# Two Flamingo layers on one core: x loaded by batch with scores a batch ahead in the first attention, the second attention written out for 8 batches with value products by pairs of units, gather and add in place of the last block

## The chip, the core and the metric

The kernel is one program for one core of a Trainium2 chip. Five engines work from their own instruction streams and wait for one another through semaphores: PE multiplies matrices (TensorE), DVE (VectorE), ACT (ScalarE) and POOL (GpSimd) work on rows and tiles, and SP issues transfers. The metric is the time of one execution on the device, in microseconds (us); less is better.

## The reference, cut to what matters

```python
# x: 8 x 256 x 512 float32 (2048 rows of 512), ctx the same shape, two gates per layer
x = x + tanh(g_xattn[0]) * attention0(layernorm(x), ctx)
x = x + tanh(g_ffn[0])   * mixture0(layernorm(x))
x = x + tanh(g_xattn[1]) * attention1(layernorm(x), mask, ctx)
x = x + tanh(g_ffn[1])   * mixture1(layernorm(x))

# attention0, per batch: a 512 x 512 softmax over the rows of q'k
scaled = einsum('bsd,bse->bde', q, k) / sqrt(512);  attn = softmax(scaled, axis=1)
out = einsum('bde,bse->bsd', attn, v)                  # k = v = ctx
# mixture0: 64 experts, the best 6 for each row, and one shared SwiGLU
# attention1: 32 heads of 16, rotary tables on q and k; one masked softmax over the row's own
#   batch, one over ctx times tanh(gate); both value products are added; then @ Wo
# mixture1: 8 experts, the best 2 for each row, softmax of their logits as weights
gate_up = einsum('th,ehj->etj', h, gate_up_proj) + bias;  gate, up = even and odd columns, clipped
expert_out = einsum('eti,eih->eth', (up + 1) * gate * sigmoid(1.702 * gate), down_proj) + down_bias
out = einsum('te,eth->th', scores, expert_out)
```

## The kernel before, in words

x stands on the chip in `t.x` as 16 tiles of 128 rows; a batch is two tiles (ST = 2). The work is a row of blocks, and each block ends with a barrier of all engines (its rows carry L100). The order inside a block is the order in which the code of each engine is written, with semaphores between the engines; no scheduler and no table moves anything.

`load_constants` loads small tables and all of x in one transfer (`g_x<-in_x`) and ends when x is there. `layer0_attention` takes statistics of all 16 tiles on DVE (L113, L116), the inverse deviations on POOL (L125, L126), and then works in a loop over batches: PE makes four blocks of scores (`a_score`, L291, 16 matmul records), DVE their maxima, ACT their exponentials, DVE the scaled ctx (`a_cts`, L241), PE the outputs (`a_out`, L300, 16 records), and DVE adds them to x (L248). ACT also issues transfers that zero the slots of the first mixture (`zero_slots`), two per batch here. `route_and_share` then begins with the statistics of all tiles again (the same helper, L113 to L126, here with the names `r_stats`), and after it transposes normalised tiles for the router (L307, then L575).

`experts` (first mixture, 468 to 1450 us) is not touched by the change.

`layer1_attention` works in units, 32 a batch: four heads of one group and one tile of 128 queries. A unit's step on PE is: scores (`q_score`, L1500), the transposes of an earlier unit's probabilities (`q_tps`, L307), the value products of a still earlier unit (`q_ot`, L1529: two of the four key blocks in one step, two in the next), and a piece of the next batch's preparation (`piece`: transposes of x, projections L1410, value projections L1420). ACT takes four exponentials a unit (L1248), copies half of the transposes (L1232), copies each finished group of `q_ot` (`q_ots`, L1240), and copies parts of the preparation (L1176, L1189); DVE does the masked maxima and the other half of the copies (L1369); POOL multiplies the probabilities by their norms (L1127) and turns the queries and keys. The parts of the preparation stand in `PARTS`: the projected queries and keys of x and the keys of ctx, in halves. Their results go out to `split` in memory in a high and a low float part and come back in another layout (`q_qs`, `q_ks`). Every engine runs batch 0, then a loop `Fori(1, B - 1)` over batches 1 to 6 (L1541 on PE), then the last batch.

`route1` makes the second mixture's routing: which rows go to which job. A job is up to 384 rows of one expert; there are 15 of 18 possible jobs here, of 1 to 3 tiles. The number of jobs is data, so the engines step over the other three by branches. `experts1` scatters the 16 tiles of normalised rows, twice, into the `jobs` part of `expert_slots` (POOL, L1895, 32 indirect transfers), adds the gated down bias to x (L1952), and goes through the jobs: transposes, gate and up products (L2028), the middle on DVE and ACT, down products (L2038), a copy to `x_eo` (DVE, L1997), and a transfer back to the job's slots (ACT, L1929). `combine_and_store` then gathers for each of the 2048 rows its two results (POOL, L2088, 32 indirect transfers to `y_y`), multiplies and adds (DVE, L2100), and writes x out (SP, L2110).

Of the kernel before, what the change touches and what calls it, by code (L numbers as in the profile page):

```python
# [12 lines left out]
P = 128  # L13
# [29 lines left out]
MJ = (T + JC - 1) // JC  # L43
LIMIT, ALPHA = 7.0, 1.702
# [88 lines left out]
def load_constants(nc, t, d):  # L133

    with ExitStack() as ctx:
# [6 lines left out]
        def _(sp):  # L142
# [5 lines left out]
            sp.dma_start(t.x[:, :, :], d["x"].rearrange("b (t p) d -> p (b t) d", p=P)).then_inc(const_in, 16)  # L148
            sp.wait_ge(const_in, 96)
# [6 lines left out]
        @block.scalar  # L156
        def _(act):
            act.wait_ge(const_in, 96)
            act.activation(t.gates[:, :], raw[:, :], ACT.Tanh)
# [8 lines left out]
def layer0_attention(nc, t, d):  # L168
# [3 lines left out]
    with ExitStack() as ctx:  # L172
# [6 lines left out]
        stats6 = ph.sb("stats6", [P, TT, 6])  # L179
        nmax = ph.sb("nmax", [P, DC])  # L180
# [5 lines left out]
        ctx_in = [ph.sem(f"ctx_in{p}") for p in range(2)]  # L186
        stats_ready, rstd_ready, q_ready, score_ready, bias_ready, prob_ready = ph.sems(
            "stats_ready rstd_ready q_ready score_ready bias_ready prob_ready")
        ctx_scaled, out_ready, x_added, batch_done, dve_step, pool_step, zero_ready = ph.sems(
            "ctx_scaled out_ready x_added batch_done dve_step pool_step zero_ready")  # L190
        block = ctx.enter_context(nc.Block())

        @block.sync
        def _(sp):
            with sp.Fori(0, B // 2) as j:
                for p in range(2):
                    b = 2 * j + p

                    sp.wait_ge(batch_done, b + 1)
                    sp.dma_start(cn[p][:, :, :], d["ctx"][ds(b, 1), :, :].rearrange("o (t p) d -> p (o t) d", p=P)).then_inc(ctx_in[p], 16)  # L200
                    sp.dma_start(ct[p][:, :, :], d["ctx_t"][ds(b, 1), :, :].rearrange("o (c p) s -> p (o c) s", p=P)).then_inc(ctx_in[p], 16)

        @block.gpsimd
        def _(pool):
            pool.sem_inc(batch_done, 2)
            pool.memset(t.zero[:, :], 0.0).then_inc(zero_ready, 1)

            pool.wait_ge(stats_ready, 1)
            row_rstd(pool, Serial(pool, pool_step, 0, 2), t)
            pool.sem_inc(rstd_ready, 1)  # L210

        @block.vector
        def _(dve):
            row_stats(dve, Serial(dve, dve_step, 0, ROW_STATS), t, stats6)
            dve.sem_inc(stats_ready, 1)
            dve.wait_ge(rstd_ready, 1)
            steps = 2 * DC
# [1998 lines left out]
```

## Time and profile before

| | us |
|---|---|
| runs | 3195.67, 3202.9, 3204.38 |
| median | 3202.9 |
| the profiled execution's own time | 3198.75 |
| its span in the profile | 3197.0 |
| PE busy | 2769.8 (87%) |
| DVE, ACT, POOL busy | 1246.3, 1041.4, 1108.3 |
| attention0 / route_and_share / experts | 17.8 to 159.7 / 160.4 to 467 / 468 to 1450 |
| attention1 / route1 / experts1 / combine_and_store | 1450.8 to 2528.8 / 2529.7 to 2604.7 / 2605.6 to 3141.5 / 3142.3 to 3196 |

The span is the part that the profiler's records cover; 1.75 us of the execution's own time lie outside it. Busy time is the sum over instructions; an engine that waits is not busy. PEclk in the views is the clock that PE was granted, 1.00 being 2.4 GHz and 0.50 being 1.2 GHz.

### The profile page before, as it was taken

To read this page: it belongs to the slowest core of one execution; us is meant where nothing else is said; L and a number is where in the kernel's file an instruction comes from. 1 tells how busy PE (TensorE), PEld (TensorE's weight loads), DVE (VectorE), ACT (ScalarE), POOL (GpSimd) and SP (SyncE) were. 2 spreads that over 40 slices of the span, in tenths; PEclk is the share of its full clock that TensorE was granted. 3 is DMA by queue.
4 is the path that set the end of the run, shared out by engine and by line. 5 is a ranking of instruction groups with operands and counts; after the bars stand their busy time and mean duration, and the time that the engine had idled before them with its cause. 6 is when DMAs were issued, how large, how long until landed. Compare 5 with 4: busy or idle time off the path is not lost. (4 is left out here: it accounts for less than half of the span.)

```text
span 3197.0 us, 54090 instructions
## 1 busy us (share of the span) xinstructions
PE 2769.8 (87%) x15206; PEld 1865.0 (58%) x15207; DVE 1246.3 (39%) x3878; ACT 1041.4 (33%) x3134; POOL 1108.3 (35%) x1555
## 2 busy tenths in 40 slices
PE   5879989999999999994899889889898677998881
PEld 2354437877777777773666656566565444555550
DVE  4442111111111111111676666666667642333323
ACT  1120001111111111111777667667678411121110
POOL 0024702323232223222666566565565431000004
PEclk9979999999999999997999999999999858999995
DMA  5497616777777777766254252441523033344335
GB/s 222 175 391 300 245 63 197 241 226 230 222 226 223 212 210 230 225 168 178 68 143 106 46 137 65 99 118 33 137 69 72 2 144 130 122 168 162 125 116 162
DMA packets 209863, 511.99 MB, mean 160 GB/s; under 512 B 24616, under 2 KB 67880, under 8 KB 199392
## 3 DMA queue, kind: packets, MB, share of 16 engines
q1 hardware_dynamic: 151424, 361.13, 35.3%
q0 software_dynamic: 33392, 81.19, 10.3%
q10 hardware_dynamic: 24816, 67.02, 5.9%
q8 instruction: 92, 1.51, 0.2%
q14 instruction: 139, 1.14, 0.1%
HBM read 327.04 MB, written 182.22 MB: 159 GB/s over the span
## 5 line engine op out<-in xcount | busy, mean ns | idle before, releaser
L1127 POOL TENSOR_SCALAR q_prob<-q_prob,q_norm 128x256 f32<-128x256 f32 x1024 | 492.6, 499 | 410.1 <-DVE q_norm L1361 410.1
L708 POOL DMA_INDIRECT rows_added<-e_eo,e_back x129 | 200.3, 1553 | 746.5 <-DVE e_eo L808 706.2
L866 PE MATMUL e_po<-e_wd,e_h 128*128 128x512 f32 (+1 forms) x774 | 343.6, 593 | 1.8 <-issue 1.3
L307 PE MATMUL q_tps<-g_ident,q_prob 128*128 128x128 f32 x2048 | 288.5, 286 | 44.1 <-POOL q_prob L1127 43.1
L851 PE MATMUL e_pg<-e_xt,e_wg 128*128 128x224 f32 (+6 forms) x1536 | 311.1, 345 | 6.8 <-DVE e_h L802 3.8
L854 PE MATMUL e_pu<-e_xt,e_wu 128*128 128x224 f32 (+6 forms) x1536 | 310.6, 345 | 0.0
L745 ACT ACTIVATE e_sg<-e_pg 128x192 f32<-128x192 f32 (+6 forms) x192 | 66.3, 347 | 715.8 <-PE e_pg L851 532.0
L851 PEld LDWEIGHTS e_pg<-e_xt,e_wg 128*128 128x128 f32 (+1 forms) x1536 | 267.1, 181 | 51.0 <-issue 35.2
L1346 DVE CUSTOM_DVE_ANT_0 q_masked<-q_score,q_mask 128x256 f32<-128x256 f32 x512 | 196.2, 420 | 258.3 <-PE q_score L1500 205.1
L307 PEld LDWEIGHTS q_tps<-g_ident,q_prob 128*128 128x128 f32 x2048 | 227.8, 145 | 111.6 <-POOL q_prob L1127 69.2
L1248 ACT ACTIVATE q_prob<-q_masked,q_ntop 128x256 f32<-128x256 f32 x512 | 256.6, 502 | 69.9 <-DVE q_ntop L1359 69.1
L854 PEld LDWEIGHTS e_pu<-e_xt,e_wu 128*128 128x128 f32 (+1 forms) x1536 | 266.9, 182 | 14.1 <-issue 1.3
L866 PEld LDWEIGHTS e_po<-e_wd,e_h 128*128 128x128 f32 (+1 forms) x774 | 141.9, 190 | 157.8 <-issue 156.8
L1248 ACT ACTIVATE q_prob<-q_score,q_ntop 128x256 f32<-128x256 f32 x512 | 232.1, 456 | 0.0
L802 DVE TENSOR_TENSOR e_h<-e_sg,e_pu 128x192 f32<-128x192 f32 (+6 forms) x192 | 72.0, 376 | 404.2 <-PE e_pu L854 380.4
L1232 ACT ACTIVATE q_probt<-q_tps 128x512 f32<-128x512 f32 x256 | 152.2, 594 | 187.2 <-PE q_tps L307 186.9
L1529 PE MATMUL q_ot<-q_probt,q_vv 128*32 128x128 f32 x4096 | 169.5, 284 | 39.3 <-ACT q_ots L1240 39.0
L1369 DVE COPY q_probt<-q_tps 128x512 f32<-128x512 f32 x256 | 174.5, 682 | 3.3 <-PE q_tps L307 3.0
L1348 DVE TENSOR_REDUCE q_top<-q_score 128x2 f32<-128x512 f32 x256 | 175.4, 685 | 0.0
L2028 PE MATMUL x_pg<-x_xt,x_wgu 128*128 128x384 f32 (+2 forms) x480 | 147.2, 454 | 31.1 <-DVE x_up L1970 30.3
L2081 POOL TENSOR_SCALAR y_addr_f<-v_addr 128x128 f32<-128x128 f32 x1 | 0.5, 536 | 493.9 <-ACTq L2070 493.9
L1500 PE MATMUL q_score<-q_ks,q_qs 64*128 64x512 f32 x512 | 132.6, 515 | 42.3 <-issue 27.4
(247 smaller groups left out, 3962.3 us busy)
## 6 DMA issues: line engine op xcount, KB each, us to landing
e_wg<-in_w_gate SPq DMA_DIRECT2D x64, 704.0 KB, 4.2
e_wu<-in_w_up SPq DMA_DIRECT2D x64, 704.0 KB, 6.5
expert_slots<-z_zero SPq DMA_DIRECT2D x32, 1160.0 KB, 30.0
e_xs<-expert_slots ACTq DMA_DIRECT2D x63, 580.0 KB, 7.3
e_wd<-in_w_down SPq DMA_DIRECT2D x128, 256.0 KB, 8.0
q_ks<-split SPq DMA_DIRECT2D x128, 256.0 KB, 8.1
x_wgu<-in_gate_up SPq DMA_DIRECT2D x15, 2048.0 KB, 8.9
split<-q_high SPq DMA_DIRECT2D x80, 256.0 KB, 2.6
```

The source lines that it names most:

```text
L307: mm = pe.transpose(psum[:, c * P:(c + 1) * P], src[:, c * P:(c + 1) * P], t.ident[:, :])
L708: pool.indirect_dma_start(out=d["y"], out_offset=bass.IndirectOffsetOnAxis(ap=back[p][:, s:s + 1], axis=0), in_=eo[p][:, s, :], in_offset= ...
L851: mm = pe.matmul(pg[q][0:m, 0:w], wg[p][:, c, f:f + m], xt[p][:, c, 0:w], start=(c == 0), stop=(c == DC - 1))
L854: mm = pe.matmul(pu[q][0:m, 0:w], wu[p][:, c, f:f + m], xt[p][:, c, 0:w], start=(c == 0), stop=(c == DC - 1))
L866: mm = pe.matmul(po[(CT * p + s) % 2][:, :], h[p][0:m, k, s * P:(s + 1) * P], wd[p][0:m, k, :], start=(k == 0), stop=(k == NF - 1))
L1127: pool.tensor_scalar(half, half, norm[u % 2][:, k:k + 1], 1.0, ALU.mult, ALU.mult).then_inc(prob_ready, 1)
L1232: act.activation(probt[v // 2 % 2][:, 2 * pr + 1, :, :], tps[:, 1, :].rearrange("p (n q) -> p n q", q=P), ACT.Copy).then_inc(probt1_ready, 1)
L1248: act.activation(prob[i % NP][:, k % 2, (k // 2) * S:(k // 2 + 1) * S], src, ACT.Exp, bias=ntop[i % 2][:, k:k + 1], accum_out=total[i % 2] ...
L1346: step.later(dve.tensor_tensor_reduce(out=masked[:, i % 2, k, :], in0=score[i % 2][:, k, 0:S], in1=mask[:, s, :], scale=1.0, scalar=FMIN, ...
L1348: step.later(dve.reduce_max(top[:, 2:4], score[i % 2][:, :, S:2 * S], axis=AX.X))
L1369: dve.tensor_copy(probt[v // 2 % 2][:, 2 * pr, :, :], tps[:, 0, :].rearrange("p (n q) -> p n q", q=P)).then_inc(probt0_ready, 1)
L1529: mm = pe.matmul(ot[32 * c:32 * c + 32, s * P:(s + 1) * P], vv[:, n, 4 * g2 + c, par * HD:par * HD + 2 * HD], probt[j % 2][:, c, n, :], st ...
```

## The change

It has five parts.

1. x is no longer loaded with the constants but batch by batch in `layer0_attention`, which is written out for the 8 batches. Statistics are taken per batch (`stats(b)`, two tiles), PE makes the scores of batch b before the outputs of batch b - 1, and the statistics that `route_and_share` needs are taken here (`stats_after`, and POOL's `find_rstd`), per batch after its add; `route_and_share` loses that part.
2. In `layer1_attention` the order of `PARTS` is now both ctx parts, then query and key halves; the weights have semaphores of their own, so that the first parts wait only for theirs; the gates' small transfer comes first.
3. The loops over batches 1 to 6 are gone on all engines: the stream is written out for 8 batches.
4. On PE the piece now stands before the value products, and the value products of two units are made at once in every second step (L1576). ACT's copy of a finished group (`q_ots`) moves to the front of its step.
5. Second mixture: a row that is scattered is 524 wide and carries its 8 gated mix weights and its token number; `out` is first written with x plus the bias part (SP, 16 transfers of 256 KB); for each job POOL gathers the rows of `out` that the job's tokens have (three indirect transfers into `before`), DVE forms `weight * result + before` in place of the copy, and POOL scatters these rows to `out` (three indirect transfers) and waits for them. Six DVE steps of `route1`, ACT's transfer of `x_eo`, and the whole of `combine_and_store` go; DVE gets four memsets and three small instructions a job.

The diff, cut to its core:

```diff
-            sp.dma_start(t.x[:, :, :], d["x"].rearrange("b (t p) d -> p (b t) d", p=P)).then_inc(const_in, 16)
...
+            for b in range(2, B):
+                load_x(b)
+                sp.wait_ge(score_ready, DC * (b - 1))
+                load_cn(b)
+                sp.wait_ge(ctx_scaled, DC * (b - 1))
+                load_ct(b)
...
+            stats(0)
+            normalise(0)
+            stats(1)
+            for b in range(B):
+                softmax(b)
+                if b + 1 < B:
+                    normalise(b + 1)
+                if b + 2 < B:
+                    stats(b + 2)
+                if b >= 1:
+                    add_output(b - 1)
+            add_output(B - 1)
...
+            for b in range(B):
+                scores(b)
+                if b:
+                    outputs(b - 1)
+            outputs(B - 1)
...
-    PARTS = ((QUERY, 0), (KEY, 0), (CONTEXT, 0), (QUERY, 1), (KEY, 1), (CONTEXT, 1))
+    PARTS = ((CONTEXT, 0), (CONTEXT, 1), (QUERY, 0), (KEY, 0), (QUERY, 1), (KEY, 1))
...
-            batch(0, first=True)
-            with act.Fori(1, B - 1) as b:
-                batch(b)
-            batch(B - 1, last=True)
+            for b in range(B):
+                batch(b, first=b == 0, last=b == B - 1)
...
+                if not tail:
+                    piece(b, i, first, last)
                 w = i - PV
-                if started(b, w, first) and not (tail and w >= NU):
+                if w % 2 and started(b, w, first) and not (tail and w >= NU):
...
-                    for n in (2 * (w % 2), 2 * (w % 2) + 1):
+                    for n in range(KT):
...
-                if not tail:
-                    piece(b, i, first, last)
...
+            for i in range(TT):
+                sp.wait_ge(x_added, i + 1)
+                sp.dma_start(d["out"][i // ST, i % ST * P:(i % ST + 1) * P, :], t.x[:, i, :]).then_inc(out_set, 16)
...
+            def add_rows(job, p):
+                pool.wait_ge(meta_ready, 2 * (job + 1))
+                pool.sem_inc(adding, 1)
+                for s in range(JT):
+                    pool.indirect_dma_start(out=before[p][:, s, :], out_offset=None, in_=out_rows,
...
+                pool.wait_ge(eo_ready, 2 + JT * (job + 1))
+                pool.sem_inc(adding, 1)
+                for s in range(JT):
+                    pool.indirect_dma_start(out=out_rows, out_offset=bass.IndirectOffsetOnAxis(ap=token[p][:, s:s + 1], axis=0),
+                                            in_=eo[p][:, s, :], in_offset=None, bounds_check=T - 1, oob_is_err=False).then_inc(stored, 16)
+                pool.wait_ge(stored, 16 * JT * (job + 1))
...
-                    dve.tensor_copy(eo[p][:, s, :], po[(JT * p + s) % 2][:, :]).then_inc(eo_ready, rest(m, s))
+                    dve.scalar_tensor_tensor(out=eo[p][:, s, :], in0=po[(JT * p + s) % 2][:, :], scalar=weight[p][:, s:s + 1], in1=before[p][:, s, :],
+                                             op0=ALU.mult, op1=ALU.add).then_inc(eo_ready, rest(m, s))
...
-def combine_and_store(nc, t, d):
```

How it moves the instructions, at three places. The first is PE in `layer0_attention`, from its start to the router's first transposes (`a_score` are the scores, `a_out` the outputs, `r_` names the next block). Before, the first passes of the loop's body and its end:

```order
L291 MATMUL a_score<-a_q,a_cn 128x512 x8
...
L300 MATMUL a_out<-a_prob,a_cts 128x512
L299 REGISTER_ALU
L300 MATMUL a_out<-a_prob,a_cts 128x512
L299 REGISTER_ALU
L300 MATMUL a_out<-a_prob,a_cts 128x512
L299 REGISTER_ALU
L300 MATMUL a_out<-a_prob,a_cts 128x512 x5
...
L283 REGISTER_ALU
L283 COMPARE_AND_BRANCH
L172 UNCONDITIONAL_BRANCH
L556 UNCONDITIONAL_BRANCH
L307 MATMUL r_pg<-g_ident,r_xns 128x128 x8
```

And with the change, where the rows repeat for every batch:

```order
L342 MATMUL a_score<-a_q,a_cn 128x512 x16
L355 MATMUL a_out<-a_prob,a_cts 128x512 x8
L342 MATMUL a_score<-a_q,a_cn 128x512 x8
...
L355 MATMUL a_out<-a_prob,a_cts 128x512 x16
L174 UNCONDITIONAL_BRANCH
L610 UNCONDITIONAL_BRANCH
L368 MATMUL r_pg<-g_ident,r_xns 128x128 x8
```

The scores of the second batch now stand ahead of the first batch's outputs, and between two batches' work no branch is left.

The second place is PE in `layer1_attention`, before at the back-edge of the loop over batches (L1541), with the last unit of a batch ahead of it and the next unit behind it:

```order
L1500 MATMUL q_score<-q_ks,q_qs 128x512 x2
L307 MATMUL q_tps<-g_ident,q_prob 128x128 x8
L1529 MATMUL q_ot<-q_probt,q_vv 32x128 x8
L1541 REGISTER_ALU
L1541 COMPARE_AND_BRANCH
L1500 MATMUL q_score<-q_ks,q_qs 128x512 x2
L307 MATMUL q_tps<-g_ident,q_prob 128x128 x8
```

With the change, the steps of a batch's preparation, here two steps with a projection of the queries (L1453); the value products are L1576, the scores L1546, the transposes L368:

```order
L1546 MATMUL q_score<-q_ks,q_qs 128x512 x2
L368 MATMUL q_tps<-g_ident,q_prob 128x128 x8
L1453 MATMUL q_out<-q_xt,q_wq 128x256 x4
L1576 MATMUL q_ot<-q_probt,q_vv 32x128 x16
L1546 MATMUL q_score<-q_ks,q_qs 128x512 x2
L368 MATMUL q_tps<-g_ident,q_prob 128x128 x8
L1453 MATMUL q_out<-q_xt,q_wq 128x256 x4
```

The value products stand behind the piece and only in every second step, 16 key-block products where 8 stood in each; the branch is gone.

The third place is POOL from the second mixture's scatters to the end of the program. Before:

```order
L1888 TENSOR_SCALAR x_addr_f<-v_addr 128x128
L1890 CAST x_to<-x_addr_f 128x128
L1895 DMA expert_slots<-u_xn,x_to 6912x512 x32
...
L2081 TENSOR_SCALAR y_addr_f<-v_addr 128x128
L2083 CAST y_frm<-y_addr_f 128x128
L2088 DMA y_y<-expert_slots,y_frm 128x512 x32
L2070 UNCONDITIONAL_BRANCH
```

With the change:

```order
L1939 TENSOR_SCALAR x_addr_f<-v_addr 128x128
L1941 CAST x_to<-x_addr_f 128x128
L1946 DMA expert_slots<-u_xn,x_to 6912x524 x32
...
L1972 COMPARE_AND_BRANCH
L1952 ISA
L1955 DMA x_before<-out,x_token 128x512 x3
L1959 ISA
L1962 DMA out<-x_eo,x_token 2048x512 x3
L1964 REGISTER_ALU
L1972 UNCONDITIONAL_BRANCH
```

The 32 gathers of the last block are gone, and in each job three gathers from `out` and three scatters to it stand on POOL, which had nothing to do there.

## Rows read from the trace of the kernel before

**Rows 1.** Table by stage (window, length, busy time and count per engine, PEclk, DMA share, GB/s):
```profile
17.60:33.00 15.40, 0.00 (x0) 0.00 (x0) 11.66 (x34) 0.00 (x0) 5.23 (x3) 1.00 0.77 290
33.00:160.00 127.00, 114.21 (x256) 48.69 (x256) 59.25 (x159) 24.89 (x64) 0.00 (x0) 1.00 0.46 181
160.00:176.00 16.00, 0.07 (x1) 0.10 (x2) 11.52 (x34) 0.00 (x0) 3.21 (x3) 0.61 0.88 279
...
3142.00:3197.00 55.00, 0.00 (x0) 0.00 (x0) 24.04 (x32) 0.00 (x0) 36.49 (x34) 0.50 0.74 229
```

**Rows 2.** PE's waits from 0 to 210 us (total, times, longest):
```profile
PE a_score L291 <- DVE a_q L222: 33.2, 1, 33.2
...
PE a_out L300 <- DVE a_cts L241: 11.5, 8, 1.4
```

**Rows 3.** Transfers issued in the first 40 us (count, KB each, us to landing):
```profile
g_x<-in_x SPq DMA_DIRECT2D x1, 4096.0 KB, 13.7
...
a_cn<-in_ctx SPq DMA_DIRECT2D x2, 512.0 KB, 4.7
```

**Rows 4.** PE's waits in the second attention, 1514 to 2529 us:
```profile
PE q_ot L1529 <- ACT q_ots L1240: 39.0, 31, 1.6
PE q_score L1500 <- issue: 27.4, 5, 6.2
```

**Rows 5.** Table of stretches from score unit 30 to unit 4: first and last of five, exit:
```profile
1750.59:1773.99 23.40, 15.44 (x157) 10.53 (x157) 13.77 (x51) 13.29 (x48) 9.19 (x20) 0.78 0.83 174
...
2276.70:2301.52 24.82, 15.57 (x158) 10.58 (x158) 13.83 (x51) 13.56 (x48) 9.19 (x20) 0.79 0.79 164
2408.86:2424.43 15.57, 12.39 (x158) 8.51 (x158) 13.44 (x52) 13.57 (x48) 9.38 (x20) 1.00 0.92 200
```

**Rows 6.** Second attention's start: timelines of ACT and of PE (start, us, row):
```profile
1469.22 0.23 ACT L1156 ACTIVATE q_head_gate<-q_head_gate 128x32 f32<-128x32 f32 x1 [40.02 <-DMA q_wo<-in_wo]
...
1475.93 6.17 PE L1410 MATMUL q_out<-q_xt,q_wq 128*128 128x256 f32 x16 [0.69 <-ACT q_xt L1161]
...
1513.73 1.22 PE L1500 MATMUL q_score<-q_ks,q_qs 64*128 64x512 f32 x4 [7.46 <-DMA q_ks<-split]
```

**Rows 7.** Steps with a piece: timelines of PE and of ACT:
```profile
1692.48 0.51 PE L1500 MATMUL q_score<-q_ks,q_qs 64*128 64x512 f32 x2
...
1693.94 0.64 PE L1529 MATMUL q_ot<-q_probt,q_vv 128*32 128x128 f32 x16
1694.51 1.99 PE L1410 MATMUL q_out<-q_xt,q_wk 128*128 128x256 f32 x8
1696.43 0.49 PE L1500 MATMUL q_score<-q_ks,q_qs 64*128 64x512 f32 x2
...
1692.86 0.58 ACT L1176 ACTIVATE q_raw<-q_out 128x512 f32<-128x512 f32 x1
...
1696.72 0.19 ACT L1248 ACTIVATION_READ_ACCUMULATOR q_prob<-q_score,q_ntop 128x1 f32 x1
```

**Rows 8.** Scatters and gathers: timeline of POOL, and us to landing of both stretches:
```profile
2609.03 0.99 POOL L1895 DMA_INDIRECT expert_slots<-u_xn,x_to  x1 [0.30 <-issue]
...
expert_slots<-u_xn,x_to POOLq DMA_INDIRECT x32, 7.5
...
y_y<-expert_slots,y_frm POOLq DMA_INDIRECT x32, 4.6
```

**Rows 9.** Two jobs on PE (one tile, three tiles), the last result on DVE, the next block on POOL:
```profile
2829.29 1.05 PE L2028 MATMUL x_pg<-x_xt,x_wgu 128*128 128x128 f32 x8
...
2845.01 2.74 PE L2028 MATMUL x_pg<-x_xt,x_wgu 128*128 128x384 f32 x8
...
2878.63 2.74 PE L2028 MATMUL x_pg<-x_xt,x_wgu 128*128 128x384 f32 x8
...
3128.80 0.69 DVE L1997 COPY x_eo<-x_po 128x512 f32<-128x512 f32 x1 [3.93 <-PE x_po L2038]
...
3142.26 0.54 POOL L2081 TENSOR_SCALAR y_addr_f<-v_addr 128x128 f32<-128x128 f32 x1 [493.91 <-ACTq L2070]
```

More of the change, by code:

```diff
@@ L194, in _, with load_x @@
         def _(sp):
[L195 to L201, printed above, removed]
+            def load_x(b):
+                sp.dma_start(t.x[:, ST * b:ST * b + ST, :], d["x"][b, :, :].rearrange("(t p) d -> p t d", p=P)).then_inc(x_in[b], 16)
@@ new lines, in outputs @@
+            def outputs(b):
+                p = b % 2
+                for s in range(ST):
+                    if b:
+                        pe.wait_ge(x_added, ST * (b - 1) + s + 1)
+                    for e in range(DC):
+                        if s == 0:
+                            pe.wait_ge(ctx_scaled, DC * b + e + 1)
+                        mm = pe.matmul(out[s][:, :], cts[p][:, e, s * P:(s + 1) * P], prob[p][:, e, :], start=(e == 0), stop=(e == DC - 1))
+                    mm.then_inc(out_ready, 1)
@@ L982, in unit @@
             return g, s, pr, 2 * g + pr
-        def is_first(b):
-            return isinstance(b, int) and b == 0
         def started(b, i, first):
@@ L1075, in _ @@
             prepare(0)
-            batch(0, first=True)
-            with sp.Fori(1, B - 2) as b:
+            for b in range(B):
                 batch(b)
-            batch(B - 2, more_x=False)
-            batch(B - 1, more=False)
         @block.gpsimd
@@ L1257, in batch @@
                     step_of(b, i, first, last)
-            batch(0, first=True)
-            with act.Fori(1, B - 1) as b:
-                batch(b)
-            batch(B - 1, last=True)
+            for b in range(B):
+                batch(b, first=b == 0, last=b == B - 1)
             for i in range(NU, NU + PV + 1):
@@ L1387, in batch @@
                 step.close()
-            batch(0, first=True)
-            with dve.Fori(1, B - 1) as b:
-                batch(b)
-            batch(B - 1, last=True)
+            for b in range(B):
+                batch(b, first=b == 0, last=b == B - 1)
             step = Serial(dve, dve_step, STEPS * B, 1)
@@ L1538, in batch @@
                     step_of(b, i, first, last)
-            batch(0, first=True)
-            with pe.Fori(1, B - 1) as b:
-                batch(b)
-            batch(B - 1, last=True)
+            for b in range(B):
+                batch(b, first=b == 0, last=b == B - 1)
             for i in range(NU, NU + PV):
@@ L1744, in _ @@
             dve.wait_ge(mix_ready, 1)
-            dve.tensor_scalar(expd[:, :, :], t.mix[:, :, :], t.gates[:, 3:4], None, ALU.mult).then_inc(mix_ready, 1)
+            dve.tensor_scalar(t.xn[:, :, MIXCOL:TOKCOL], t.mix[:, :, :], t.gates[:, 3:4], None, ALU.mult).then_inc(mix_ready, 1)
             dve.wait_ge(mix_ready, 2)
-            for k in range(K1):
-                slot = over(t.addr[:, :, k])
-                step(dve.tensor_tensor(taken[:, :, 0:E1], place[:, :, :], slot, ALU.is_equal))
-                step(dve.tensor_tensor(taken[:, :, 0:E1], taken[:, :, 0:E1], expd[:, :, :], ALU.mult))
-                step(dve.reduce_sum(t.weight[:, :, k], taken[:, :, 0:E1], axis=AX.X))
             step.close()
```

420 lines of the change are left out of this document (216 added, 204 removed).

## The prediction

> **What bounds the kernel now.** I read the table by stage first, then the waits of PE in each stage, then timelines at the places where PE stands still. PE is busy for 87% of the span, and where it works without a gap the change takes nothing from it; what there is to win lies in stages where PE has nothing to do, and in its waits. The reader should see four such places in [rows 1, 2]: 33.2 us until the first scores, the waits inside the first attention, 16.0 us with 0.07 us of PE at 160 to 176 us, and 55.0 us without PE at the end. In the second attention PE waits 39.0 us for ACT's copy of a group and 27.4 us in five stops "for issue" [rows 4]. Those five are the five returns of the loop over batches. [Rows 5] price them: the stretch from score unit 30 to score unit 4 of the next batch takes 23.40 us at the first return and 24.82 at the fifth (120.36 for all five), and 15.57 us at the one boundary that is straight code (the loop's exit), at nearly the same counts of instructions. PE's granted clock is 0.78 and 0.79 in the two shown and 1.00 at the exit, so a stop costs the missing time and then slow products.
>
> **A. First attention and its statistics: -38.5 us.** PE's first scores wait until 33.15 us [rows 2]: x in one transfer lands 13.7 us after its issue [rows 3], then DVE takes 11.66 us for 34 instructions [rows 1], of which one batch needs six (about 2.4 us), and POOL the deviations. With x by batch the first 512 KB should land as ctx does, in 4.7 us or less [rows 3]; with the small constants (an estimate of 5 us: five issues and a landing), the barrier and about 4 us for six DVE instructions and two of POOL, PE begins at about 14: -19. PE's work is 114.21 us for 256 records [rows 1]; it waits 11.5 us in eight stops of up to 1.4 us between scores and outputs [rows 2]. With the next scores in between seven stops go and one short one stays: -10. DVE needs per batch about 11.3 us (59.25 us / 8 for what it does today [rows 1], and twice 1.35 + 0.3 us of statistics, from 11.66 / 17 for a tile) against 14.3 us of PE: PE still bounds. At the end 16.0 us of statistics ahead of the router's first transposes [rows 1] become the last two tiles' own, 3 us, and the router's small transfers, up to 4 us, which the statistics hid so far: -9.5. The zeroing transfers go on at the same pace; the scatter that waits for them has slack. Bounds: -33 to -46 (the lower end if PE keeps its full clock into the router: the 16 us of idleness are 0.61 in [rows 1]).
>
> **B. Second attention's start: -14.** ACT waits 40.02 us for the last weight, the gates' copy holds DVE, and the projections begin at 1475.93 and the scores at 1513.73 [rows 6]. Now the ctx parts run while x is normalised. x should land 5 us after the barrier; the ctx parts take one 6.2 (as the first part today) and one 3.6 to 6.2 us, then the transposes: queries from about 1472.5 (-3.5). From there 37.8 us led to the scores, with a ctx half's copies, outputs and inputs between the first keys and their return; these are now earlier, and I take 28: first scores at about 1501, and masks a little better. Bounds -4 to -18.
>
> **C. The stream written out: -42.5.** The five stretches sum to 120.36 us; at 15.57 each they would be 77.85 [rows 5]; what is over, 42.5 us, is 27.4 us of stops [rows 4] and some 15 us of slow products and late followers behind them. By the Trainium skill, Runtime: NRT & Kernel Launch, section "Instruction fetch mechanics", instructions are streamed in sequence and only a taken branch out of the loaded part stalls, which would leave rival 3 below no chance; the trace agrees so far, with 27.4 us of stops at the five returns and none at the exit [rows 4, 5]. Bounds: 0 to -43.
>
> **D. Value products by pairs, the copy moved to the front: -10.** The 39.0 us for the copy in 31 stops [rows 4] go almost wholly: PE asks for it two steps after the group is done. But steps become uneven. A step with a piece takes 3.95 us today, by the starts in [rows 7]: 1.46 scores and transposes, 0.57 values, 1.92 piece. Now it is 3.38 without values and 4.53 with them, the sum unchanged. ACT follows each unit's scores and ends its exponentials at 1696.91, 4.43 us after the unit's scores began at 1692.48, then copies the part of the preparation (0.58 us) [rows 7], for which the next piece waits. In a step behind a short one the piece may start 1.46 us after its scores, and the copy is ready at 4.4 + 0.6 - 3.38 = 1.6: a stop of some 0.1 us, four a batch; with an extra copy (high part) ahead of it 0.6 to 0.7, three a batch; and about 1.7 in the short steps that transpose x, where the moved copy stands ahead of the one that PE waits for. That is about 4 us a batch against 39.0 / 8 = 4.9. I take -1.1 for seven batches and -2.5 for the last. Bounds: -39 (nothing given back) to +20 (twice the stops).
>
> **E. `route1`: -2**: six DVE steps less and one more, some 0.33 us apart.
>
> **F. Start of `experts1`: +3.** 4.2 MB more go out while weights, scatters and bias sums already fill the queues (scatters land in 7.5 us [rows 8]); at some 400 GB/s that is 10 us, most of it behind the POOL's issuing of 32 scatters at 0.99 + 0.30 us each [rows 8]. DVE's four memsets of 1536 columns stand ahead of the bias sums; I estimate each at no more than twice the 0.69 us of a copy of 512 columns [rows 9]. Bounds 0 to +8.
>
> **The jobs: 0.** Per job POOL issues 3 scatters (3 x 1.29 us), waits until they land (7.5 us in a crowd [rows 8]), and issues 3 gathers (landing 4.6 [rows 8]): 16 to 20 us from one job's result to the next job's `before`. A job of three tiles takes 2878.63 - 2845.01 = 33.6 us, so it is hidden; one of one tile takes 2845.01 - 2829.29 = 15.7 us [rows 9], where DVE may wait up to 4 us, four times, and PE has two buffers of results. The Trainium skill speaks against this edit, DMA: Bandwidth & Descriptors, section on the anatomy of one DMA: some 2.0 us fixed a transfer, most of it the receipt of the write, plus its bytes at 436 GB/s. By that, 256 KB would be 2.6 us, and the round trip 13 us; the rows are longer, and the sum goes by them. Bounds 0 to +12.
>
> **G. `combine_and_store` gone: -52.** Its stretch is 55.0 us [rows 1]. In its place stands the last job's scatter. The last result is at 3128.80, and the next block begins at 3142.26 since DVE steps over three absent jobs for 12 us [rows 9]. POOL's scatter: 3129.6 + 3.9 + 3 to 7 = about 3138, then it too must step over the absent jobs, which I price between ACT's 4 us and DVE's 12: end at 3142 to 3150, taken 3145 with the barrier. Bounds -44 to -55.
>
> **Sum.** -38.5 - 14 - 42.5 - 10 - 2 + 3 + 0 - 52 = -156. Against the profiled execution's own 3198.75 that is 3042.75; that execution is 4.15 us below the median 3202.9, so against the median 3046.9. I forecast **3045 us**.
>
> **Rivals.**
> 1. *The group copy's gain stays.* If ACT's copies are never late, D is -39: 3016. For it: [rows 7] leave it within 0.1 us in most steps. Against: three steps a batch carry a second copy.
> 2. *ACT becomes the bound of the uneven steps.* If every short step stops PE by 0.7 us and the transposing steps by more, some 30 us more than taken: 3075.
> 3. *The written-out stream stalls too.* If PE or ACT wait for instructions at each batch anyway, C is lost: 3087. Against it: the loop's entry and exit show no stop.
> 4. *Slower than before.* The read, add and write of `out` for each job bounds `experts1`. It needs 156 / 15 = 10.4 us lost in every job, a round trip of 33.6 + 10.4 = 44 us against the 16 to 20 above: it decides only if gathers and scatters land in 16 us and more. At 50 us a job: 3045 + 15 x 16.4 = 3291. Between this and nothing, one-tile jobs exposed by 10 us each: 3085.
> 5. *The first attention does not run ahead:* if DVE's longer list (11.3 us of 14.3) delays each batch by 1.4 us, A is -27: 3056.
>
> **How the numbers follow.** Forecast within 15 us (with 5 and small shifts of A, B, G): 0.57. Rival 1: 0.16. Rival 2: 0.12. Rival 3: 0.07. One-tile jobs exposed or F at its bound and more: 0.05. Rival 4: 0.03. The range runs from rival 1 with A and B at their better ends (3005) to rivals 2 and 3 (3085). 0.3% is 10 us, about what a measurement of this kernel can tell from no change; only a part of rival 4 comes near it: faster 0.96, same 0.01, slower 0.03.
>
> **What the profile would show.** A: first scores at 13 to 16 us, PE's wait for `a_cts` once, router transposes at 135 to 141. B: scores at 1501 - 38.5, about 1463. C: no wait "for issue" in the second attention, clock 1.00 across boundaries. D: no wait for `q_ots`, new waits of `q_out` for ACT's `q_raw` or `q_high`, about 4 us a batch. Jobs: DVE's results wait for a gather only after one-tile jobs. G: the span ends 14 to 20 us after the last result. The forecast is wrong if instruction waits stay in straight code, if ACT's copies stop PE in most steps, or if POOL's transfers land far later than 7.5 us.

## The result, and the profile after

The changed kernel took 2998.27 us in the median of four runs (2997.36 to 3001.89) against 3200.35 for the kernel before: ratio 0.9371, interval 0.9354 to 0.9388. It is 202 us faster; forecast were 156 us less, 3045 us, and a range from 3005 to 3085. The profiled execution's span is 2997.3 us, 199.7 less than before's 3197.0. The table takes the span apart at the same events in both traces (the router's first transposes, the barrier ahead of the second attention, its first and last scores, the first products of a job, the last result), beside the terms of the forecast.

| stretch | forecast | measured |
|---|---|---|
| A: start, first attention, router's statistics | -38.5 | -36.0 |
| route_and_share and experts, after the router's first transposes | 0 | -2.2 |
| B: second attention to its first scores | -14 | -9.0 |
| C: five boundaries between batches | -42.5 | -42.5 |
| D: rest of the second attention's steps | -10 | -25.6 |
| E, F: route1, start of experts1 | +1 | +4.8 |
| jobs: first products to last result | 0 | -37.1 |
| G: last result to the end | -52 | -52.0 |
| sum | -156 | -199.6 |

The table by stage, changed kernel (columns as in [rows 1]): first attention from its first scores, the gap ahead of the router, and the end from the last result.

```profile
14.70:132.40 117.70, 113.81 (x256) 49.78 (x256) 79.19 (x214) 24.90 (x64) 13.04 (x28) 0.99 0.64 244
132.40:139.90 7.50, 0.00 (x0) 0.00 (x0) 3.26 (x7) 0.00 (x0) 1.66 (x3) 0.86 0.10 23
...
2981.10:2997.30 16.20, 0.00 (x0) 0.00 (x0) 0.75 (x1) 0.00 (x0) 3.00 (x3) 0.60 0.01 3
```

PE's waits in the first 200 us of the changed kernel:

```profile
PE a_score L342 <- DVE a_q L273: 14.7, 1, 14.7
PE r_pg L368 <- DMA r_slot_base<-in_slot_base: 7.6, 1, 7.6
PE a_score L342 <- issue: 3.8, 1, 3.8
```

The first scores come at 14.7 us (forecast about 14) and the stops for `a_cts` of [rows 2] are gone, but there is one stop of 3.8 us behind the first batch's scores, and PE waits 7.6 us for the router's small table. From the last outputs to the router 7.5 us are left of the 16.0 us of [rows 1], where the forecast had 3 for statistics and up to 4 for the table.

The boundaries between batches in the changed kernel, from score unit 30 to score unit 4, first and fifth of the former five, and the one into the last batch:

```profile
1695.60:1711.10 15.50, 12.19 (x158) 8.73 (x158) 13.80 (x50) 14.67 (x55) 11.11 (x23) 1.00 0.84 204
...
2174.16:2189.80 15.64, 12.17 (x158) 8.72 (x158) 13.89 (x50) 14.67 (x55) 11.09 (x23) 1.00 0.90 216
2295.51:2312.12 16.61, 13.63 (x158) 9.84 (x157) 13.48 (x52) 14.89 (x55) 11.09 (x23) 0.90 0.91 212
```

Where [rows 5] have 23.40 and 24.82 us at a granted clock of 0.78 and 0.79, the same stretches now take 15.50 and 15.64 us at 1.00; all five sum to 77.8.

PE's waits in the changed second attention, those that [rows 4] did not have or had smaller:

```profile
PE q_score L1546 <- ACT q_prob L1299: 15.2, 33, 3.4
PE q_out L1453 <- ACT q_raw L1223: 12.9, 21, 1.3
...
PE q_out L1463 <- ACT q_vv L1246: 8.5, 15, 0.8
PE q_out L368 <- ACT q_xt L1208: 5.7, 7, 0.9
PE q_out L1463 <- ACT q_raw L1223: 5.5, 7, 0.8
PE q_out L1453 <- ACT q_xt L1208: 5.2, 7, 0.8
PE q_out L1453 <- ACT q_cxt_raw L1223: 3.7, 14, 0.3
```

`q_prob` are the exponentials, `q_raw`, `q_cxt_raw`, `q_vv` and `q_xt` the copies of the preparation. The wait for the group copy (39.0 us in [rows 4]) is gone. The waits of `q_out` for ACT, forecast at about 4 us a batch, are 12.9 + 8.5 + 5.7 + 5.5 + 5.2 + 3.7 = 41.5 us, 5.9 for each of the seven batches that prepare another. So the returned waits were larger than forecast and the gain still was. All of PE's waits between the first and the last scores sum to 115.3 us before, of which 27.4 are the five stops for issue, and to 95.9 us in the changed kernel: outside the returns PE waited 8 us more, so term D's gain is not in the waits. Two steps with a piece on PE show it (`q_tps` transposes, L1453 the piece, `q_ot` the value products):

```profile
1765.56 0.50 PE L1546 MATMUL q_score<-q_ks,q_qs 64*128 64x512 f32 x2
1765.99 1.09 PE L368 MATMUL q_tps<-g_ident,q_prob 128*128 128x128 f32 x8
1767.35 2.00 PE L1453 MATMUL q_out<-q_xt,q_wq 128*128 128x256 f32 x8 [0.26 <-ACT q_cxt_raw L1223]
1769.27 1.08 PE L1576 MATMUL q_ot<-q_probt,q_vv 128*32 128x128 f32 x32
1770.29 0.50 PE L1546 MATMUL q_score<-q_ks,q_qs 64*128 64x512 f32 x2
1770.72 1.09 PE L368 MATMUL q_tps<-g_ident,q_prob 128*128 128x128 f32 x8
1771.65 1.89 PE L1453 MATMUL q_out<-q_xt,q_wq 128*128 128x256 f32 x8
1773.47 0.49 PE L1546 MATMUL q_score<-q_ks,q_qs 64*128 64x512 f32 x2
```

The pair takes 1773.47 - 1765.56 = 7.91 us, as two steps of 3.95 in [rows 7] did, though it holds a wait of 0.26 us. The last step, without values or wait, takes 3.18 us; [rows 7] less its values would be 3.38.

In the jobs I forecast no change. DVE's stops of the kernel before and PE's waits for DVE there, which none of my rows showed, total, times, longest:

```profile
DVE x_gate L1963 <- issue: 59.0, 6, 12.9
```

```profile
PE x_pg L2028 <- DVE x_up L1970: 30.3, 5, 10.4
```

and DVE's waits in the jobs of the changed kernel:

```profile
DVE x_eo L2073 <- DMA x_before<-out,x_token: 27.3, 3, 14.1
...
DVE x_gate L2041 <- issue: 4.6, 4, 1.2
```

and PE's for DVE there:

```profile
PE x_pg L2105 <- DVE x_up L2048: 3.7, 4, 1.8
```

The 59.0 us "for issue" are down to 4.6, and PE's 30.3 us of waits for `x_up` to 3.7. The jobs as a whole, before and with the change (columns as in [rows 1]):

```profile
2658.45:3128.80 470.35, 422.20 (x1424) 251.71 (x1424) 161.66 (x336) 88.63 (x131) 0.00 (x0) 0.95 0.37 129
```

```profile
2547.89:2981.14 433.25, 410.87 (x1424) 242.64 (x1424) 169.94 (x379) 88.75 (x131) 87.20 (x86) 1.00 0.45 157
```

So 26.6 of the 37.1 us are waits of PE (of all kinds, 48.8 us before and 22.2 after), and some 11 are the same 1424 matmul records in less time, at a granted clock of 1.00 instead of 0.95. The gathers held DVE three times, at the results of the three jobs of one tile, 27.3 us in all, 14.1 at the longest; PE felt at most the 3.7 us. At the end POOL issues the last job's scatters (start, us):

```profile
2982.82 1.03 POOL L1962 DMA_INDIRECT out<-x_eo,x_token  x1 [2.98 <-DVE x_eo L2073]
...
2985.46 0.97 POOL L1962 DMA_INDIRECT out<-x_eo,x_token  x1 [0.30 <-issue]
```

The last result is at 2981.14 us and the span ends 16.1 us later, against 68.2 before: term G to the tenth. But its parts are not those of the forecast. By POOL's own branches in the trace the scatters were down 6.4 us after the last result (forecast about 9), and the absent jobs were stepped over in 1.4 us (priced between 4 and 12). Then a drain stands on POOL for 7.4 us, which no term had; nothing else works meanwhile:

```profile
2988.90:2996.50 7.60, 0.00 (x0) 0.00 (x0) 0.00 (x0) 0.00 (x0) 0.00 (x0) 0.50 0.00 0
```

### The profile page after: what moved, and what is told of

Read it like the earlier page. It is cut to its first block and busy times, and to the rows that moved or that the text cites. A ratio compares the mean times of both kernels' runs of the same rounds, so it can differ in the third digit from the quotient of the medians.

```text
span 2997.3 us, 52469 instructions
## 1 busy us (share of the span) xinstructions
PE 2710.7 (90%) x15206; PEld 1854.4 (62%) x15207; DVE 1242.3 (41%) x3890; ACT 1030.6 (34%) x3134; POOL 1173.4 (39%) x1639
## 5 line engine op out<-in xcount | busy, mean ns | idle before, releaser
L368 PE MATMUL q_tps<-g_ident,q_prob 128*128 128x128 f32 x2048 | 280.4, 280 | 39.6 <-POOL q_prob L1174 37.7
L368 PEld LDWEIGHTS q_tps<-g_ident,q_prob 128*128 128x128 f32 x2048 | 221.3, 142 | 105.2 <-POOL q_prob L1174 77.1
L1546 PE MATMUL q_score<-q_ks,q_qs 64*128 64x512 f32 x512 | 129.3, 501 | 27.0 <-ACT q_prob L1299 15.2
L2115 PE MATMUL x_po<-x_wd,x_h 128*128 128x512 f32 x296 | 132.7, 604 | 11.8 <-DVE x_h L2060 8.2
L2105 PE MATMUL x_pg<-x_xt,x_wgu 128*128 128x384 f32 (+2 forms) x480 | 138.1, 431 | 4.5 <-DVE x_up L2048 3.7
L1962 POOL DMA_INDIRECT out<-x_eo,x_token x45 | 45.2, 1004 | 243.8 <-DVE x_eo L2073 194.7
```

The costliest lines, as they stand in the source:

```text
L368: mm = pe.transpose(psum[:, c * P:(c + 1) * P], src[:, c * P:(c + 1) * P], t.ident[:, :])
L2105: mm = pe.matmul(psum[k % 2][:, 0:m * P], wgu[p][:, c, half, k * P:(k + 1) * P], xt[p][:, c, 0:m * P], start=(c == 0), stop=(c == DC - 1))
L2115: mm = pe.matmul(po[(JT * p + s) % 2][:, :], h[p][:, k, s * P:(s + 1) * P], wd[p][:, k, :], start=(k == 0), stop=(k == NF - 1))
```

## The experiments

All are compared by their profiles at the events of the table. From profile to profile of kernels that differ nowhere there, the second attention's first scores moved by up to 7 us and the jobs by up to 5, its steps by less than 3. Four edits were also run several times for their time.

**1. Where did the 37 us in the jobs come from?** The first edit is made to move the place of DVE's job loop in its instruction stream.

```diff
+        pad = ph.sb("pad", [P, 164])
...
+            for k in range(164):
+                dve.memset(pad[:, k:k + 1], 0.0)
             dve.wait_ge(bias_in, 16)
```

> The kernel before with 164 memsets of one column on DVE ahead of its job loop in experts1, where DVE has been idle for 24 us; they do nothing but move the loop in DVE's instruction stream by 164 places, to about where it stands in the changed kernel. Question: where did the 30.3 us of PE's waits for x_up in the jobs go, which the forecast left at 0? Theory P (place of the loop): DVE's 59.0 us in six stops for issue are fetches of instructions after jumps, and depend on where the loop lies in its stream; with the shift DVE's waits for issue ahead of x_gate fall from 59.0 to under 15 us, PE's waits for x_up from 30.3 to under 8, and the kernel is 20 to 35 us faster (ratio 0.990 to 0.994). Rival Q (ACT's transfer of x_eo stands in the way): nothing changes, ratio 1.000.

The second takes out ACT's transfer:

```diff
-                    with act.If(n > job):
-                        by_load(act, job, store)
...
-                    dve.wait_ge(stored[p], 16 * j)
```

> The kernel before without ACT's transfer of x_eo to the slots, and without the waits for it (the combining block then reads old slots, so the output is not the reference's). Theory P: DVE's six stops for issue stay at 50 to 65 us and PE's waits for x_up at 25 to 35. Rival Q: both fall to what the changed kernel has, 4.6 and 3.7 us, and the span is about 30 us shorter.

b_pad164: 3153.93 us, ratio to the kernel before 0.9858 (0.9828 to 0.9888). The jobs take 432.0 us against 470.4 before and 433.3 in the changed kernel, and the tail 62.0 instead of 68.2. Its DVE stops, PE's waits for DVE, and the instruction queue's transfers in the jobs (packets, MB, share):

```profile
DVE x_gate L1966 <- issue: 6.0, 3, 2.1
```

```profile
PE x_pg L2031 <- DVE x_up L1973: 1.1, 3, 0.6
```

```profile
q14 instruction: 5, 0.04, 0.1%
```

The same queue in the jobs of the kernel before, and of the changed kernel:

```profile
q14 instruction: 34, 0.28, 0.2%
```

```profile
q14 instruction: 6, 0.05, 0.1%
```

34 packets of instructions were fetched while the stops stood there, 5 and 6 where they do not. b_nostore keeps everything: 56.8 us of stops in six, PE's waits 28.7, jobs 466.8 us, span 3193.8. So it is the place of the loop, and ACT's transfer has no part: theory P holds, Q falls. The shift alone gave 44 us, more than P's 20 to 35: 38.3 in the jobs and 6.3 behind the last result, where DVE is past the three absent jobs after 1.6 us instead of 12.5. The edit also takes 164 columns of memory ahead of the jobs' tiles, and no run moves these alone; that the packets come and go with the stops speaks for the code's place.

> The changed kernel with 92 memsets of one column on DVE ahead of its job loop: this puts the loop, counted in places modulo 256, about where it stands in the kernel before. Theory P: the stops come back, DVE's waits for issue ahead of x_gate rise from 4.6 us to 30 to 60 and PE's waits for x_up from 3.7 to 15 to 30; span 2997.3 becomes 3010 to 3030. Rival Q: no change, 2997 within 4.

> The changed kernel with 212 memsets of one column ahead of DVE's job loop, so that the loop begins at place 140 modulo 256, where the kernel before with written-out loops had it and kept its stops. If the place modulo 256 is what decides: DVE's waits for issue ahead of x_gate rise to 30 to 60 us. If the changed kernel's job loop is free of stops whatever its place (the shift by 92 left it so): 4 to 8 us again.

> The kernel before with 64 memsets of one column ahead of DVE's job loop, which then begins at place 84 modulo 256. Stops are known at places 20 and 140 with this loop's length of 266, none at 184. If they depend on the place alone and 20 to 140 is one stretch, DVE's waits for issue ahead of x_gate stay at 50 to 65 us and PE's waits for x_up near 30. If not, they fall under 15 and 8.

These move the loop by 92 and 212 places in the changed kernel and by 64 in the kernel before, with the same memsets. a_pad92: jobs 434.3 us, PE's waits 3.7, span 2995.5; the stops did not come back, against P's number. a_pad212: they did, jobs 493.2 us, span 3053.8, with 36 packets of instructions; here the profile names them differently, since the first instruction of a job now has a transfer's semaphore among its waits:

```profile
DVE x_skip L2034 <- DMA out<-x_eo,x_token: 66.0, 6, 13.2
```

```profile
PE x_pg L2108 <- DVE x_up L2051: 47.6, 7, 11.8
```

```profile
q14 instruction: 36, 0.29, 0.3%
```

b_pad64: 6.0 us of stops, jobs 432.4 us, 3156.63 us. So the place decides between 3.7 and 47.6 us of PE's waits in one and the same code, but "between two bad places is bad" fell, and so did the place alone, which I counted in DVE's instructions modulo 256 (a count that no view shows): with the loop of before, places 20 and 140 stop and 84 and 184 do not; with the longer loop of the change 140 stops and 20 and 184 do not. The rule stays open. What is shown is that moving the code gives or takes what the jobs gained, with gather and add (a_pad92, a_pad212) and without (b_pad164): the change got its 37 us there by where the code came to lie.

**2. The written-out stream.**

```diff
-            with pe.Fori(1, B - 1) as b:
-                batch(b)
+            for b in range(1, B - 1):
+                batch(b)
```

and so on each engine for b_unrolled; a_peloop puts PE's loop alone back into the changed kernel.

> The kernel before with the loops over batches of the second attention written out on all five engines, nothing else. Term C: the five stretches at the former returns take 15.6 us each, PE's waits for issue there are 0, the second attention is 42.5 us shorter. The job loop of experts1 also moves in DVE's stream, so by theory P its 59.0 us of stops may go or stay; so ratio 0.987 if they stay and down to 0.977 if they go.

> The changed kernel with PE's loop over batches 1 to 6 back in the second attention; the other engines stay written out. If PE's own fetch at the return makes the whole of term C, the five boundaries cost 7 to 9 us each again, span +35 to +45. If the other engines' returns made part of it (DVE had 37.4 us of stops for issue there), it is less: 20 to 30.

b_unrolled: 3147.68 us, ratio 0.9835 (0.9815 to 0.9855); the second attention takes 949.7 us against 994.4, so -44.7 for -42.5 forecast; no wait for issue is left on PE there. DVE's stops in the jobs stayed (60.7 us). a_peloop: +31.6 us in the second attention (957.9 against 926.3), 6.3 at each of the five returns: most of term C is PE's own return. That the rest belongs to the other engines' returns is likely, not shown; no run put those back alone.

**3. What made term D 15 us better than forecast?** First the part alone, on the kernel before: pairs of units, the piece ahead of them, and the moved copy.

> The kernel before with part 4 alone: value products of two units at once behind the piece, ACT's group copy at the front of its step; loops and everything else as before. The forecast's own terms: 39.0 us of waits for the group copy go and about 4 us a batch come back as waits of q_out for ACT's copies, net -10. Theory V (groups): the changed kernel's trace has these returned waits (42 us) and still gains about 25 us, since each group of 16 value products on PE costs about 0.23 us for going over to it and back (0.57 us for 16, 1.01 us for 32, and transposes 1.03 us long ahead of them against 0.93 ahead of a piece), and 128 of 256 groups go: -29 us of this. Expected by V: the second attention 22 to 30 us shorter, ratio 0.990 to 0.993; by the forecast 10 us, ratio 0.997.

b_pairs: 3164.62 us, ratio 0.9889 (0.9859 to 0.9919), second attention 962.6 us: -31.9. Then its parts one by one. b_order moves the piece ahead of the value products and does nothing else; b_otsfront moves ACT's copy; a_valfirst and a_each take the order and the pairs out of the changed kernel. Ahead of each stands what I expected; theory V (the number of groups) and theory O (the order of kinds) are the two causes that I tried, and "kind" is the shape of the weights that a group loads.

```diff
+                if not tail:
+                    piece(b, i, first, last)
                 w = i - PV
                 if started(b, w, first) and not (tail and w >= NU):
...
-                if not tail:
-                    piece(b, i, first, last)
```

> The kernel before with one edit: in each step of the second attention on PE the piece stands ahead of the value products; no pairs, the group copy at its old place, the loops kept. Theory O (order of kinds): a weight load of PE runs under the matmuls before it only where both are full 128 by 128 ones, as from the transposes to the piece; from and to scores (64 rows) and value products (32 columns) it waits. In the kernel before each step has four such changes, in this one three with the piece behind the transposes: about 0.19 us less in each step with a piece (3.95 becomes 3.76), some 200 steps, so the second attention is 30 to 40 us shorter, with the 39.0 us of waits for the group copy left in place or somewhat less. Rival (the forecast, which priced the order at nothing): 994.4 us within 5.

> The kernel before with one edit: ACT's copy of a finished group stands at the front of its step. The forecast's own term for this part: the 39.0 us of waits for it fall to under 5, but the copies behind it come later; the second attention 15 to 35 us shorter. If other waits take their place in full, 994.4 within 5.

> The changed kernel with value products in every step again (two of four key blocks each), behind the piece; the group copy stays at the front of ACT's step. Theory V: 128 more groups of products on PE at 0.23 us: the second attention is 25 to 30 us longer where PE bounds, less what the even steps save of waits for ACT's copies. The forecast's terms: the uneven steps go and with them some 25 to 30 us of waits: the second attention is 20 to 30 us shorter.

> The changed kernel with the value products (still by pairs) ahead of the piece again. Theory O: the second attention is longer: every second step has four changes of kind again instead of three, 13 pairs a batch at about 0.2 us, 20 us at most, less what the later piece spares of waits for ACT's copies (41 us in all in the changed kernel): net 0 to +20. Rival: the order costs nothing and the spared waits win, 10 to 25 us shorter.

| kernel | order | pairs | copy in front | written out | second attention, us |
|---|---|---|---|---|---|
| before | no | no | no | no | 994.4 |
| b_order | yes | no | no | no | 957.1 |
| b_otsfront | no | no | yes | no | 957.5 |
| b_pairs | yes | yes | yes | no | 962.6 |
| b_unrolled | no | no | no | yes | 949.7 |
| changed kernel | yes | yes | yes | yes | 926.3 |
| a_each | yes | no | yes | yes | 907.9 |
| a_valfirst | no | yes | yes | yes | 907.3 |

b_order's steps (PE timeline):

```profile
1682.80 0.49 PE L1500 MATMUL q_score<-q_ks,q_qs 64*128 64x512 f32 x2
1683.22 1.09 PE L307 MATMUL q_tps<-g_ident,q_prob 128*128 128x128 f32 x8
1684.15 1.89 PE L1410 MATMUL q_out<-q_xt,q_wk 128*128 128x256 f32 x8
1685.98 0.64 PE L1531 MATMUL q_ot<-q_probt,q_vv 128*32 128x128 f32 x16
1686.55 0.50 PE L1500 MATMUL q_score<-q_ks,q_qs 64*128 64x512 f32 x2
```

A step takes 1686.55 - 1682.80 = 3.75 us where [rows 7] have 3.95: 0.93 from transposes to piece instead of 1.03 to the value products, and 1.83 for a piece behind transposes instead of 1.92. The timeline of PE's weight loads shows where the time goes. Before (start, us, row, idle before):

```profile
1689.98 0.38 PEld L1529 LDWEIGHTS q_ot<-q_probt,q_vv 128*32 128x32 f32 x16 [0.17 <-issue]
1690.55 1.59 PEld L1410 LDWEIGHTS q_out<-q_xt,q_wq 128*128 128x128 f32 x8 [0.20 <-issue]
1692.48 0.19 PEld L1500 LDWEIGHTS q_score<-q_ks,q_qs 64*128 64x128 f32 x2 [0.33 <-issue]
```

and in the changed kernel:

```profile
1770.72 0.85 PEld L368 LDWEIGHTS q_tps<-g_ident,q_prob 128*128 128x128 f32 x8 [0.25 <-issue]
1771.54 1.60 PEld L1453 LDWEIGHTS q_out<-q_xt,q_wq 128*128 128x128 f32 x8
```

Before, each group's first load comes 0.17 to 0.33 us behind the loads ahead of it. In the change the piece's loads begin at 1771.54, with no gap, 0.11 us ahead of its first product at 1771.65: only there do two full 128 by 128 kinds follow each other. The steps are as theory O had them, and the stage before and in b_order too gives PE less busy time:

```profile
1513.73:2508.17 994.44, 877.90 (x7848) 604.06 (x7848) 667.54 (x2450) 724.17 (x2479) 597.55 (x1110) 0.96 0.37 89
```

```profile
1510.62:2467.68 957.06, 853.34 (x7847) 601.77 (x7847) 677.88 (x2453) 719.37 (x2479) 597.65 (x1111) 0.96 0.38 93
```

The edit gave -37.4 us: 24.6 are PE's busy time for the same products at the same mean clock, 12.5 are waits (102.8 us in all instead of 115.3). Of the 39.0 us of waits for the group copy 3.4 are left, against theory O, which left them in place, and 25 us of waits of `q_out` came back. That the kinds are the reason fits all rows shown; no run changed a kind alone. b_otsfront: -36.9 us with 6.2 us of waits for the copy left, and nothing in their place: the forecast's first rival, for this edit alone. Theory V fell: with pairs taken out (a_each) the second attention was 18.4 us shorter, not 25 to 30 longer; the forecast's terms had said 20 to 30 shorter. And a_valfirst, whose order should have cost up to 20 us, saved 19.0; its steps:

```profile
1756.31 0.50 PE L1546 MATMUL q_score<-q_ks,q_qs 64*128 64x512 f32 x2
...
1757.76 1.08 PE L1574 MATMUL q_ot<-q_probt,q_vv 128*32 128x128 f32 x32
1758.77 1.99 PE L1453 MATMUL q_out<-q_xt,q_wq 128*128 128x256 f32 x8
1760.70 0.50 PE L1546 MATMUL q_score<-q_ks,q_qs 64*128 64x512 f32 x2
...
1763.88 0.50 PE L1546 MATMUL q_score<-q_ks,q_qs 64*128 64x512 f32 x2
```

A pair takes 1763.88 - 1756.31 = 7.57 us with no wait, 7.91 above. Where PE waits for ACT ahead of a piece, it pays the 0.26 us and also the loads that can't run ahead: 1.36 us from transposes to piece and 1.92 for the piece, instead of 0.93 and 1.82, 0.53 us in all for a wait of 0.26. In both kernels that lack one of the two, the second attention is 18 to 19 us shorter than with both, where every second step is too short for ACT. Pairs have no run alone on the kernel before. In a_each, with equal steps, `q_out` waits 25.0 us for ACT instead of 41.5.

**4. The start of the jobs.** a_outlater moves the 16 transfers of x to `out` behind the first jobs' loads.

> The changed kernel with the 16 transfers that write x to out moved behind the scatters' end and the loads of the first two jobs' rows. Theory F1: the 4.8 us by which the first job's transposes came later than the sum of the earlier stages are made by these writes in the full queues and in SP's stream: PE's first transposes of a job come 3 to 5 us earlier against the last scores of the second attention (151.4 us behind them in the changed kernel, 146.7 before). Rival F2: they are made by DVE's memsets and by the wider scattered rows: no more than 1 us is won.

A job's first transposes came 5.2 us earlier against the last scores (146.2 us behind them instead of 151.4) and 6.3 us against the second router's first transposes, so F1 holds for the place, but the jobs then took 437.4 us instead of 433.3 and `route1` began 1.1 us later: span 2997.1 against 2997.3. The jobs vary by that much without the edit, so whether the crowd only moved is not settled.

**5. A faster version.**

> The changed kernel once more, on the same chip as the next one, to compare the two. Ratio to the kernel before 0.937; median about 2998.

> The changed kernel with the value products by pairs ahead of the piece, timed beside the changed kernel. By its one profile (second attention 907.3 us against 926.3, and a start that varies by some 5 us) it is 19 to 24 us faster: ratio to the kernel before 0.929 to 0.932, median 2974 to 2980. If the one profile was luck, 2998 within 5.

after_again: 3001.25 us, ratio to the kernel before 0.9384 (0.9371 to 0.9397). a_valfirst_again: 2977.67 us (2968.78 to 2985.02), ratio 0.9306 (0.9290 to 0.9322). On one chip the version with value products by pairs ahead of the piece is 23.6 us faster than the changed kernel; second attention 906.1 against 927.5. It beats both kernels. Expected were 19 to 24 us.

## Why the prediction was wrong

The forecast's direction and its bounding places were right, and term C with its mechanism, to less than a microsecond. A and B were 2.5 and 5.0 us too large. Term G has the right number by luck: the last scatters and the absent jobs took less than priced, and a drain of 7.4 us made up for it. Part of what it gained, 6.3 us, also goes by moving the code alone. The time fell below the range by two steps that failed, both with too small a gain; with either of them right the time would have stayed in the range.

**"The jobs: 0."** This term is the main failure: it gained 37.1 us. I priced the gather and scatter chain, which is hidden as I wrote (about 4 us of PE's waits), and did not ask about the 30.3 us for which PE waited in the jobs already, nor what DVE did in them. These waits came from six stops of DVE of up to 12.9 us ahead of the first instruction of a job: 19.1 us at two jobs of one tile, 25.4 at two of two tiles and 14.5 at two of three. Behind them PE's clock was lower too. b_pad164 and a_pad212 take them away and bring them back by moving the loop. The Trainium skill, Runtime: NRT & Kernel Launch, section "Instruction fetch mechanics", says that a taken branch whose target isn't loaded forces a fetch; the fetched packets (34 against 5) agree. I used that rule for the loop that the change removes and not for one that it merely displaces.

**"Value products by pairs, the copy moved to the front: -10."** It was -25.6. I took each group's time as the same in any order. The waits for the copy went, as forecast (39.0 us); the returned waits were 41.5 us instead of about 28; and the order of the groups on PE, priced at nothing, paid for more than that: 0.2 us in a step where transposes run into the piece, 24.6 us of busy time in b_order. The forecast named the other way to more gain (rival 1, the copies never late) and gave it 0.16; its condition did not hold in this kernel, and b_otsfront shows it where no step is made short.

**A, B, F.** In A the start gave 18.4 us for my 19, the stretch of the products 8.1 for my 10, with a stop of 3.8 us behind the first scores where I had one short one, and the gap ahead of the router 9.5 as forecast. DVE's load a batch, 11.3 us in the forecast, is 10.7 by the terms that stand beside it; measured were 79.19 / 8 = 9.9. In B the first query part began 21.2 us behind the barrier, as forecast (1472.5 less 1450.8 is 21.7); from it to the scores it took 32.8 us for my 28, which is the whole miss. E and F together were +4.8 where I had +1; with the writes to `out` moved back a_outlater has the jobs begin 5.2 us earlier.

**The rivals.** 2 (uneven steps) was half right: the stops were there at 1.5 times their forecast, but the time fell. 3 (straight code stalls) has next to nothing for it: PE's waits for issue in the written-out second attention are 2.6 us in seven. 4 (the round trip bounds) neither: three of DVE's waits, at the three jobs of one tile, but 14.1 us at most where I had up to 4. 5 didn't come: 117.7 us for the first attention's products against 114 of work.

## What to carry to other kernels

Read every "issue" wait inside a loop with data-dependent branches, and treat it as movable by any edit that shifts that engine's code; it can also be listed as a wait for a transfer, as in a_pad212, and the instruction queue's packets tell; before crediting an edit in such a loop, shift the code alone with a few small instructions. On PE count not only the products but the changes of kind between groups, and put groups of full 128 by 128 weights next to each other; a short wait of PE can cost more than its length there (0.53 us for 0.26 in the step above). If two edits each take time from the same step, try them apart: here the changed kernel is faster with either order or pairs than with both.

## What the runs showed of the hardware

- 164 or 64 one-column memsets, placed where DVE is idle, made a 3200 us kernel 44 and 42 us faster, and 212 made the changed one 57 us slower (64 and 212 in one run each). Instruction packets in the jobs: 34 to 36 with the stops, 5 to 6 without.
- PE's first weight load of a group came 0.17 to 0.33 us behind the loads ahead of it where the kinds differ (128 by 128, 64 rows, 32 columns), and without a gap from transposes to projections.
- A gather of a job's rows by POOL, with 256 KB a transfer, was on its way 3.4 us in the median (2.1 to 7.8), and the next job's gathers began 7.6 us in the median behind the issue of the last job's scatters.
- At the router PE ran at a granted clock of 0.50, its lower level, for some 20 us behind a gap of 7.5 us (139.9 to 161.5 us of the changed kernel), as it did before behind 17 us: the shorter gap did not spare the slow stretch.
- A drain of 7.4 us stood on POOL at the end of the changed kernel and of each of its variants, behind its last indirect transfers, with no engine at work.
